# Softmax totals seeded by the first two quads and joined by DMA, and a last stage with three weight buffers

**Profile.** The page is one execution under the profiler, slowest core; times in us unless marked ns, Lnnn a source line. Parts: engine busy times, 40 slices in busy tenths (PEclk is TensorE's granted clock), DMA queues, the critical chain, the costliest instruction groups (busy, mean ns, idle before and its releaser), DMA issues. The chain is left out here.

```text
span 1437.4 us, 19679 instructions
## 1 busy us (share of the span) xinstructions
PE 1383.6 (96%) x7340; PEld 911.0 (63%) x7340; DVE 859.0 (60%) x1356; ACT 704.5 (49%) x1277; POOL 796.1 (55%) x268
## 2 busy tenths in 40 slices
PE   7999999999999999999999999999999986979899
PEld 6678888888755555555555555555555533767587
DVE  5333434343478877787787778778877404356432
ACT  4222222222256666676666667666766763421211
POOL 4000000000059999999899999899999945221332
PEclk9999999999999999999999999999999998989999
DMA  7386675757558888878888788878886645110120
GB/s 265 110 255 192 191 216 175 240 168 224 168 159 208 183 217 188 212 179 208 204 189 204 186 199 191 212 180 210 189 211 165 147 88 180 59 60 2 35 83 30
DMA packets 110707, 243.66 MB, mean 170 GB/s; under 512 B 18017, under 2 KB 51041, under 8 KB 95138
## 3 DMA queue, kind: packets, MB, share of 16 engines
q1 hardware_dynamic: 99250, 159.74, 37.5%
q0 software_dynamic: 11376, 82.84, 25.9%
HBM read 99.39 MB, written 53.61 MB: 106 GB/s over the span
## 5 line engine op out<-in xcount | busy, mean ns | idle before, releaser
L732 DVE TENSOR_REDUCE parts<-pass 128x1 f32<-128x512 f32 x952 | 580.5, 681 | 146.2 <-PE pass L649 144.8
L772 POOL TENSOR_TENSOR pool_sum<-prob,pool_sum 128x2048 f32<-128x2048 f32 x123 | 573.9, 4666 | 22.9 <-ACT prob L804 14.0
L804 ACT ACTIVATE prob<-score 128x512 f32<-128x512 f32 x993 | 504.4, 620 | 161.2 <-PE score L664 161.0
L664 PE MATMUL score<-qs,keys 97*128 97x512 f32 x993 | 404.8, 411 | 2.9 <-PEq L85 2.5
L649 PE MATMUL pass<-keys,qs 96*128 96x512 f32 x952 | 379.9, 399 | 0.0
L664 PEld LDWEIGHTS score<-qs,keys 97*128 97x128 f32 x993 | 187.6, 189 | 149.4 <-issue 91.6
L677 PE MATMUL out_ps<-prob,vh 128*32 128x512 f32 x2048 | 242.9, 598 | 3.7 <-ACT prob L804 3.7
L754 POOL DMA_DIRECT2D dma_sum<-prob x16 | 9.7, 603 | 390.1 <-ACT prob L804 390.1
L649 PEld LDWEIGHTS pass<-keys,qs 96*128 96x128 f32 x952 | 181.5, 191 | 37.3 <-issue 7.2
L244 ACT ACTIVATE khi<-proj,bk_sb 128x512 fp32r<-128x512 f32 x64 | 44.1, 690 | 218.3 <-PE proj L394 218.3
L677 PEld LDWEIGHTS out_ps<-prob,vh 128*32 128x32 f32 x2048 | 55.1, 109 | 125.1 <-issue 94.8
(11 more groups left out here) (199 smaller groups left out, 1360.6 us busy)
## 6 DMA issues: line engine op xcount, KB each, us to landing
dma_sum<-prob POOLq DMA_DIRECT2D x79, 1024.0 KB, 9.6
keys<-keys_high SPq DMA_DIRECT2D x112, 256.0 KB, 5.4
keys_high<-khi SPq DMA_DIRECT2D x16, 1024.0 KB, 4.4
keys_low<-klo SPq DMA_DIRECT2D x16, 1024.0 KB, 7.8
values<-o_part SPq DMA_DIRECT2D x16, 1024.0 KB, 8.7
vh<-values SPq DMA_DIRECT2D x32, 512.0 KB, 6.8
o_part<-in_ctxT SPq DMA_DIRECT2D x15, 1024.0 KB, 10.8
keys<-keys_low SPq DMA_DIRECT2D x56, 256.0 KB, 6.0
```

The costliest lines, as they stand in the source:

```text
L664: pe.matmul(score_bank(h, k)[:, :], keys[0:KM, u, k * P:(k + 1) * P], qs[0:KM, h % 3, :], start=True, stop=True).then_inc(score_ready, 1)
L732: dve.tensor_reduce(parts[:, n % C, n // C:n // C + 1], pass1[n % UNIT_BANKS][:, :], AX.X, ALU.max).then_inc(part_done, 1)
L772: pool.tensor_tensor(total, four(q), total, ALU.add).then_inc(pool_added, 1)
L804: act.activation(prob[:, k % SLOTS, :], score_bank(h, k)[:, :], ACT.Exp, scale=1.0 / math.sqrt(HD)).then_inc(exp_done, 1)
```

**Starting point.**

| | us |
|---|---|
| Time, median of 3 (lowest to highest) | 1441.51 (1437.69 to 1441.74) |
| Profiled execution: its own time, its span | 1439.1, 1437.4 |
| Busy in the span: TensorE, VectorE, GpSimd, ScalarE | 1383.6, 859.0, 796.1, 704.5 |
| Stretch 404 to 1120 (716.0 us, 15 heads): TensorE busy, GpSimd busy, DMA share | 715.17, 654.19, 0.81 |
| Stretch 1189 to 1366 (177.0 us, last stage until the router's coefficients): TensorE busy | 148.04 |
| Stretch 1366 to 1437.4 (71.4 us, the other expert tiles): TensorE busy | 68.19 |
| DMA queue of GpSimd over the span: moved, share of 16 engines | 82.84 MB, 25.9% |

**Task.**

```python
def _L0_xattn_ref(query, key, value, ...):
    q, k, v = query @ Wq + bq, key @ Wk + bk, value @ Wv + bv     # then split into 16 heads of 32
    scores = jnp.einsum('bhqd,bhkd->bhqk', q, k) / jnp.sqrt(jnp.asarray(HEAD_DIM, q.dtype))
    attn = jax.nn.softmax(scores, axis=-1)
    out = jnp.einsum('bhqk,bhkd->bhqd', attn, v)
    return out.transpose(0, 2, 1, 3).reshape(B, S, D_MODEL) @ Wo + bo
...
x = x + _L0_xattn_ref(_layernorm(x, axis=-1), ctx_1024, ctx_1024, ...)
x = x + _L0_attn_ref(_layernorm(x, axis=-1), ...)   # q, k = elu(.) + 1, running sums of k v and of k
x = x + _L0_ffn_ref(_layernorm(x, axis=-1), ...)    # softmax router, top 2 of 8 experts
```

**Modification.** In the attention, ScalarE writes the exponentials of quads 0 and 1 right into `dma_sum` and `pool_sum`, so that the ring serves 14 quads of a head and the first copy and the first two-operand add go. Quad 15 is now a D quad. Behind quad 2 of the following head GpSimd issues one more DMA add, of `pool_sum` into `dma_sum`, and at step 40 (was 12) TensorE multiplies only `dma_sum` with ones. In the last round, two rounds' last sums are made: those of the head before at step 40, and its own at the end, from the parts as before. GpSimd's add of quad 2 waits until TensorE has multiplied quad 1 with the values.

In the last stage the high and low weights have three buffers instead of two, and ScalarE splits them earlier; small tensors move into `masked` to make room. The ELU of a tile starts before the sum of the tile ahead of it; two of four copies go to VectorE; the first tiles of experts 0 and 1 are taken in a mixed order, and five of them are copied out of PSUM (`spill`) so that their banks are free before the router's coefficients are there.

```diff
 AHEAD = 8
 BURSTS = {12: (0, 1), 21: (2, 3), 30: (4, 5, 6), 40: (7, 8), 49: (9, 10), 58: (11, 12, 13)}
 TAIL_AT, TAIL = 3, (14, 15)
-DEN_AT = 12
+DEN_AT = 40
+TOTAL_AT = 2
 UNITS = C * (KEYS // 512)
 PARTS = UNITS + 1
 BANKS, UNIT_BANKS = 3, 4
@@ -45,7 +46,7 @@
 
 
 
-OWNER = "DBBDBBDBBDBBDBBP"
+OWNER = "DBBDBBDBBDBBDBBD"
 LAST_OWNER = "DBBDBBDBPDPPPPPP"
 
 
...
@@ -504,12 +505,12 @@
 
 def pool_adds(h, q=QUADS - 1):
 
-    return (len(quads_of(OWNER, "B")) - 1) * h + max(sum(k <= q for k in quads_of(owners(h), "B")) - 1, 1)
+    return (len(quads_of(OWNER, "B")) - 1) * h + sum(k <= q for k in quads_of(owners(h), "B")) - 1
 
 
 def dma_adds(h, q=QUADS - 1):
 
-    return 16 * (len(quads_of(OWNER, "D")) * (h // 2) + sum(k <= q for k in quads_of(owners(h), "D")))
+    return 16 * (len(quads_of(OWNER, "D")) * (h // 2) + sum(k <= q for k in quads_of(owners(h), "D")) - 1)
 
 
 def attend(nc, scratch, ident, ones, stacks, maxima, o_part, den_d):
...
@@ -570,8 +571,23 @@
             n = k + AHEAD
             return h + 1 + n // UNITS, n % UNITS
 
-        def four(k):
-            return prob[:, (4 * k) % SLOTS:(4 * k) % SLOTS + 4, :].rearrange("p a n -> p (a n)")
+        FIRST = 2
+
+        def ring(h, q):
+
+            return (QUADS - FIRST) * h + q - FIRST
+
+        def four(h, q):
+
+            if q == 0:
+                return dma_sum[:, h % 2, :]
+            if q == 1:
+                return pool_sum[:, h % 2, :]
+            r = 4 * ring(h, q) % SLOTS
+            return prob[:, r:r + 4, :].rearrange("p a n -> p (a n)")
+
+        def one(h, k):
+            return four(h, k // 4)[:, k % 4 * S:(k % 4 + 1) * S]
 
         @block.sync
         def _(sp):
@@ -674,7 +690,7 @@
                     if q % (QUADS // 2) == 0:
                         pe.wait_ge(v_in[q // (QUADS // 2)], 16 * (h + 1))
                     for j in range(4):
-                        m = pe.matmul(out_ps[j * HD:(j + 1) * HD, :], vh[:, 4 * q + j, :], prob[:, (4 * q + j) % SLOTS, :],
+                        m = pe.matmul(out_ps[j * HD:(j + 1) * HD, :], vh[:, 4 * q + j, :], one(h, 4 * q + j),
                                       start=q == 0, stop=q == QUADS - 1)
                     m.then_inc(pv_done, 1)
                 if h < H - 1:
...
@@ -686,22 +702,21 @@
                     if q == mine[0]:
                         pe.wait_ge(den_evac, h)
                     for j in range(4):
-                        m = pe.matmul(den_bank(h)[j * HD:(j + 1) * HD, :], ones[:, 0:HD], prob[:, (4 * q + j) % SLOTS, :],
+                        m = pe.matmul(den_bank(h)[j * HD:(j + 1) * HD, :], ones[:, 0:HD], one(h, 4 * q + j),
                                       start=q == mine[0], stop=False)
                     m.then_inc(den_fed, 1)
 
             def denominators(h):
                 bank = den_bank(h)
-                pe.wait_ge(dma_added[h % 2], dma_adds(h))
+                pe.wait_ge(dma_added[h % 2], dma_adds(h) + (16 if h < H - 1 else 0))
                 if h < H - 2:
                     pe.wait_ge(part_done, PARTS * (h + 2) + DEN_UNIT + 1)
+                for j in range(4):
+                    m = pe.matmul(bank[j * HD:(j + 1) * HD, :], ones[:, 0:HD], dma_sum[:, h % 2, j * S:(j + 1) * S],
+                                  start=h < H - 1, stop=h < H - 1)
                 if h < H - 1:
-                    for q in quads_of(OWNER, "P"):
-                        for j in range(4):
-                            pe.matmul(bank[j * HD:(j + 1) * HD, :], ones[:, 0:HD], prob[:, (4 * q + j) % SLOTS, :],
-                                      start=q == quads_of(OWNER, "P")[0], stop=False)
-                for j in range(4):
-                    pe.matmul(bank[j * HD:(j + 1) * HD, :], ones[:, 0:HD], dma_sum[:, h % 2, j * S:(j + 1) * S], start=False, stop=False)
+                    m.then_inc(den_done, 1)
+                    return
                 pe.wait_ge(pool_added, pool_adds(h))
                 for j in range(4):
                     m = pe.matmul(bank[j * HD:(j + 1) * HD, :], ones[:, 0:HD], pool_sum[:, h % 2, j * S:(j + 1) * S],
@@ -716,9 +731,11 @@
                         unit(to, n)
                     if k == TAIL_AT and h:
                         values(h - 1, TAIL)
+                    if k == DEN_AT and h == H - 1:
+                        denominators(h - 1)
                     if k in BURSTS:
                         values(h, BURSTS[k])
-                    if k == DEN_AT and h:
+                    if k == DEN_AT and 0 < h < H - 1:
                         denominators(h - 1)
             values(H - 1, TAIL)
...
@@ -746,30 +763,31 @@
         def _(pool):
             def fold(h, q):
 
-                n = quads_of(owners(h), "D").index(q)
+                if q == 0:
+                    return
                 pool.wait_ge(exp_done, KT * h + 4 * q + 4)
-                if n == 0:
-                    if h > 1:
-                        pool.wait_ge(den_done, h - 1)
-                    pool.dma_start(dma_sum[:, h % 2, :], four(q)).then_inc(dma_added[h % 2], 16)
+                if q == quads_of(owners(h), "D")[1]:
+                    pool.wait_ge(pv_done, QUADS * h + 1)
                 else:
                     pool.wait_ge(dma_added[h % 2], dma_adds(h, q) - 16)
-                    pool.dma_start(dma_sum[:, h % 2, :], four(q), accum_op=ALU.add).then_inc(dma_added[h % 2], 16)
+                pool.dma_start(dma_sum[:, h % 2, :], four(h, q), accum_op=ALU.add).then_inc(dma_added[h % 2], 16)
 
             def add(h, q):
-                quads = quads_of(owners(h), "B")
-                at = quads.index(q)
-                if at == 0:
+                if q == 1:
                     return
                 total = pool_sum[:, h % 2, :]
                 pool.wait_ge(exp_done, KT * h + 4 * q + 4)
-                if at == 1:
-                    if h > 1:
-                        pool.wait_ge(den_stored[h % 2], 16 * (h // 2))
-                    pool.tensor_tensor(total, four(quads[0]), four(q), ALU.add).then_inc(pool_added, 1)
+                if q == 2:
+                    pool.wait_ge(pv_done, QUADS * h + 2)
                 else:
                     pool.wait_ge(pool_added, pool_adds(h, q) - 1)
-                    pool.tensor_tensor(total, four(q), total, ALU.add).then_inc(pool_added, 1)
+                pool.tensor_tensor(total, four(h, q), total, ALU.add).then_inc(pool_added, 1)
+
+            def fold_total(h):
+
+                pool.wait_ge(pool_added, pool_adds(h))
+                pool.wait_ge(dma_added[h % 2], dma_adds(h))
+                pool.dma_start(dma_sum[:, h % 2, :], pool_sum[:, h % 2, :], accum_op=ALU.add).then_inc(dma_added[h % 2], 16)
 
             for h in range(H):
                 for q in range(QUADS):
@@ -777,20 +795,26 @@
                         fold(h, q)
                     if owners(h)[q] == "B":
                         add(h, q)
+                    if q == TOTAL_AT and h:
+                        fold_total(h - 1)
 
         @block.scalar
         def _(act):
             def slot_free(h, q):
 
-                ago = SLOTS // 4
-                h, q = (h, q - ago) if q >= ago else (h - 1, q - ago + QUADS)
-                if h < 0:
+                if q < FIRST:
+                    if h > 1:
+                        act.wait_ge(den_done, h - 1)
+                        if q == 1:
+                            act.wait_ge(den_stored[h % 2], 16 * (h // 2))
                     return
+                r = ring(h, q) - SLOTS // 4
+                if r < 0:
+                    return
+                h, q = r // (QUADS - FIRST), r % (QUADS - FIRST) + FIRST
                 own = owners(h)
                 act.wait_ge(pv_done, QUADS * h + q + 1)
-                if own[q] == "P" and h < H - 1:
-                    act.wait_ge(den_done, h + 1)
-                elif own[q] == "P":
+                if own[q] == "P":
                     act.wait_ge(den_fed, quads_of(own, "P").index(q) + 1)
                 elif own[q] == "D":
...
@@ -801,7 +825,7 @@
                 if k % 4 == 0:
                     slot_free(h, k // 4)
                 act.wait_ge(score_ready, KT * h + k + 1)
-                act.activation(prob[:, k % SLOTS, :], score_bank(h, k)[:, :], ACT.Exp, scale=1.0 / math.sqrt(HD)).then_inc(exp_done, 1)
+                act.activation(one(h, k), score_bank(h, k)[:, :], ACT.Exp, scale=1.0 / math.sqrt(HD)).then_inc(exp_done, 1)
 
             def values_out(h):
                 act.wait_ge(pv_done, QUADS * (h + 1))
@@ -833,6 +857,13 @@
     LINEAR_V, LINEAR_Q, LINEAR_K, LINEAR_O, EXPERTS = 1, 2, 3, 4, 5
     WEIGHTS = EXPERTS + E
     RING = 3
+    ORDER = [(0, 0), (0, 1), (1, 0), (0, 2), (1, 1), (0, 3), (1, 2), (1, 3)] + [(e, t) for e in range(2, E) for t in range(C)]
+    SPILL = 5
+
+    def tiles_until(e, t=None):
+
+        return max(n for n, (x, y) in enumerate(ORDER) if x == e and t in (None, y)) + 1
+
     with ExitStack() as ctx:
         def sb(name, shape, dt=F32):
```

(112 more changed lines are left out.)

**Effect.** New time over old: 1.0923, so slower.

The changed kernel took 1573.78 us (median of 4, 1572.64 to 1582.22) against 1441.62 us, a ratio of 1.0923 with a 95% interval of 1.0894 to 1.0951. It is 132 us slower.

A forecast was written before the change was run, and what follows sets the result against it. The prediction took TensorE as the attention's bound before the change and GpSimd's in-order chain after it. It summed 1441.5 + 25 + 30 - 4 - 8 = 1484 us and predicted 1480 us, range 1408 to 1525.

The forecast's parts named there:

- What sets a head's length: Attention heads: TensorE alone would need 47.4 us, GpSimd would decide with a cycle of 50.8 us, 1.7 us over before.
- GpSimd's chain: GpSimd in each attention head: one landing 9.6, new issue 0.6, four triples 40.6, together 50.8 us; 25 us in 15 heads.
- a quad that waits behind two transfers: Attention: quad 3's transfer shares the engines with the new add's, quad 6 waits for it; 2 us a head, 30 us.
- 25 + 30 - 4 = 51: Attention's forecast loss: 25 us for GpSimd's cycle, 30 us for the shared transfers, less 4 us for the ring of exponentials.
- the landing of quad 15: GpSimd's new add must wait for it in each head: landing 9.6 us, with only one add of about 4.7 us between.
- The 4 us for the ring: Attention: the ring of exponentials takes up some 4 us of the loss, once.
- TensorE's saving: Attention: one group of sums instead of three, about 0.86 us each, takes 26 us off TensorE in 15 heads.
- The last stage: After the attention: pipelined ELU parts, earlier weight splits and spilled expert tiles cut TensorE's 29 us idle by 8 us.
- The strongest way to the other side: Attention: GpSimd's wait for quad 15 is hidden, the 26 and 8 us come through, about 1408 us; faster has 0.22.

**Why the direction was right and the size was not.**

The main cause of the 132 us is SyncE's blocked queue. The store of the denominators stands in SyncE's order ahead of the loads that go out during the following head. The change moved the sums from step 12 to step 40, so the store, and with it all those loads, waits until then. The loads bunch up into 8 us, the small row of maxima is issued right behind them and lands after a median of 12.2 us instead of 2.5, and TensorE can't start the next head: 108.7 us of wait in 14 heads. Shown both ways: one wait for step 40 ahead of the store made the kernel before 112 us slower (1553.3 against 1441.6 us), and in the changed kernel without the DMA add of the total, moving the store alone took the time from 1575.9 to 1421.4 us, 155 us.

The steps of the prediction, one by one:

- **What sets a head's length.** The prediction looked at TensorE and GpSimd, and named GpSimd as what would decide. This is the step that failed. SyncE's order wasn't looked at and has no term in the sum, though the diff moved the event that its store waits for by 28 steps. With the queue blocked, taking GpSimd's added transfer away left the time where it was (1575.9 against 1573.8 us), and with the queue blocked in the kernel before, which has no such transfer, 112 us were lost. The loss of the changed kernel is there without the mechanism given for it, and so far its direction was right by luck.
- **GpSimd's chain.** From one new add to the next the prediction counted a landing, the new issue, four triples of an issue and two adds, and 2 us for a quad that waits behind two transfers: 52.8 us in a head. Behind the blocked queue this was hidden. With the store moved it showed: a head took 55.0 us and the kernel 1524.6 us, so the direction would have been right by it. But its size was short: the attention took 873.5 us against 783.2 before, 90 us more where the sum had 25 + 30 - 4 = 51. GpSimd's own waits for transfers were not the short term. They made (44.1 + 34.0) / 15 = 5.2 us in a head, where the forecast had 9.6 - 0.6 - 4.7 = 4.3 for the landing of quad 15 and 2 for the other. What the sum lacked is the row of maxima: with the added transfer TensorE waited 54.1 us for it in 12 heads, without it 1.0 us. The price of the added transfer alone was 103 us (1524.6 against 1421.4 us without it), and issuing it two quads later, with the sums four steps later, took 47 of them back. The 4 us for the ring were not measured by themselves.
- **TensorE's saving.** 0.86 us a group was right. With both obstacles out of the way and one group saved instead of two, a head went from 49.2 to 48.4 us.
- **The last stage.** Forecast 8 us less; in the two traces it is 250.2 - 242.3 = 7.9 us. How much each of its parts gave was not measured.
- **The strongest way to the other side.** It said about 1408 us if the waits were hidden. They were not, but the nearest thing to it, with the store moved and the total summed by TensorE, took 1421.4 us: 13 us above 1408, which is the group that TensorE keeps (0.86 x 15).

The time adds up from the traces. From 404 us to the end of the attention the changed kernel took 924 us and the one with both causes out 774 us (length, busy time of PE, PEld, DVE, ACT and POOL, granted clock, DMA share, GB/s):

```profile
404.00:1328.00 924.00, 797.01 (x4214) 439.41 (x4212) 588.92 (x967) 540.63 (x1057) 717.55 (x232) 0.91 0.81 175
```

```profile
404.00:1178.00 774.00, 767.41 (x4333) 428.99 (x4331) 583.93 (x967) 534.58 (x1056) 705.62 (x217) 0.99 0.84 189
```

TensorE's three waits for DMA in the first (row 108.7, keys 9.1, total 5.0) make 123 us. Its busy time is 30 us longer, though it has one group fewer in each of 15 heads, 13 us of work, so some 43 us are to be explained. They are the clock: summed over stretches of 1 us with a granted clock below 0.75, nearly all of them at 0.50 (the 1.2 GHz level), TensorE was busy for 92 us in the first and for 12 us in the second. Behind the wait that ended at 863.1 us a score and a pass matmul together took 0.85 us at 0.50, against 0.47 us at full clock. Taken as work at half speed, the 80 us make an estimate of 40 us lost. "TensorE: Matmul & The Clock Gate" in the Trainium skill, section "Part 1: The HAM clock gate", says that the array drops to half its clock when idle and comes back after sustained work; with a clock of 0.50 behind the wait and 0.96 from 867 us on, the trace agrees.

Why a transfer of 2 KB lands after 12 us is in part argued. The DMA share was 1.04 and 1.05 while the row was under way, and 0.45 only from 867 us. In the kernel before, the keys ahead of the row had gone out by 831.6 us, their landing takes a median of 5.4 to 6.0 us, and the row followed at 838 us. The share was 0.62 from there to 845 us:

```profile
838.00:845.00 7.00, 7.00 (x46) 3.82 (x40) 5.73 (x10) 4.43 (x10) 7.00 (x3) 1.00 0.62 117
```

"DMA: Bandwidth & Descriptors" in the Trainium skill, section "Queues, rings and completion order", says that SyncE's transfers use one ring on each engine and that each engine takes a ring's descriptors in order and turns between queues by packets. That fits the row, issued behind the keys and landed late. No run issued the row from another engine, so its place behind the keys in that order and the full DMA engines are not told apart.

The part of the 103 us that belongs to the added load of 1 MB a head, and not to its place, isn't settled: issued later, the add still cost 56 us, with a new wait of TensorE for the total in it.

**What to carry to other kernels.**

When a change moves an event, list every instruction on every engine that waits for it, also on the engines that only issue transfers, and ask what stands behind that wait in the same queue: a store whose date nobody cares about can hold back loads that have one. Look at the smallest transfer on the path, and at how little slack it had; here it is the row of maxima, issued 4.9 us before the next head starts in the kernel before (837.99 and 842.91 us).
When two causes fill the same slack, taking one out shows little or nothing: take them out together as well, or the first result will acquit the wrong one. Here the added transfer cost nothing that could be told while the queue was blocked, and 103 us once it was free.

**What the runs showed of the hardware.**

One more DMA add of 1 MB in each head, 15 in all, cost 103 us where it was issued 0.6 us ahead of another one, and 56 us where an add of GpSimd lay between. The DMA share of the attention is 0.84 without it, so there was little room for it; that this load is what the row of maxima feels is argued, not separated.

A wait costs TensorE more than its length. The kernel before, with one wait ahead of its store, does the same work on TensorE in the attention, and its 14 waits of 5.6 us brought 39.8 us more of busy time (817.6 against 777.8 us) at a mean granted clock of 0.92 instead of 1.00: 2.8 us for each.
